# Attention and FP4 FFN block: another path for the last batch's softmax sums, and FFN scales, splits and units at other slots

## The edit

In the head, the nine transposes of the FFN weights go to three slots instead of one, their copies to the last of these, and the input's powers of two from slot 18 to 26; the first maxima are split before the first input is rounded. Layer norm statistics and root steps of the first batches go to other slots. In the batches, the FFN scales go from slots 12 and 22 to 20 and 24, the powers of two from 14 and 26 to 22 and 29 (in the last batch 19 and 21, 20 and 23). The second gate goes from slot 6 to 8, the second up from 8 to 10. GpSimd splits Q ahead of the last maxima, and takes the first half's quotient and rounding behind all four hidden products. At the end, the first half of the heads gets its inverses through DRAM while the batch still runs; for the second half TensorE transposes the raw context, VectorE inverts the sums there and spreads them, TensorE transposes them back, and VectorE multiplies and adds; the last hidden transposes go to three banks, scT[0], scT[1] and misc.

```diff
@@ -50,9 +50,9 @@
 SLOTS = H * TT // 2
 EARLY = 6
 GROUPS = (slice(0, TT), slice(TT, 2 * TT), slice(2 * TT, EARLY * TT), slice(EARLY * TT, NB * TT))
-STAT_SLOTS = (4, 9, 20, 23, 25, 26, 30)
+STAT_SLOTS = (18, 20, 21, 23, 25, 29, 30)
 ROOT_BATCH = 3
-ROOT_SLOTS = (4, 8, 9, 10, 12, 14, 16, 18, 20, 21, 23, 25, 26, 27, 30, 31)
+ROOT_SLOTS = (4, 10, 12, 13, 14, 16, 18, 20, 21, 23, 25, 26, 27, 29, 30, 31)
 ROOT_STEPS = len(ROOT_SLOTS)
 ROOT = (2.0 ** 63.5) * 0.9715
 TILES = H * TT
@@ -74,15 +74,16 @@
 
 LAG = 16
 LAST_SCORES = SLOTS - LAG
-WEIGHTS = 22
+WEIGHTS = (20, 22, 24)
 UNITS = {0: ("xqT", 0, 0), 2: ("gate", 0, 0), 4: ("up", 0, 0), 5: ("mT", 0, 1),
-         6: ("gate", 0, 1), 7: ("xnT", 2, 0), 8: ("up", 0, 1), 9: ("k", 2, 0), 11: ("q", 2, 0),
+         7: ("xnT", 2, 0), 8: ("gate", 0, 1), 10: ("up", 0, 1), 9: ("k", 2, 0), 11: ("q", 2, 0),
          12: ("gate", 0, 2), 13: ("mT", 0, 2), 14: ("up", 0, 2), 15: ("v", 2, 0),
          16: ("gate", 0, 3), 17: ("qrot", 2, 0), 18: ("up", 0, 3), 19: ("hT", -1, 0),
          20: ("hT", -1, 1), 21: ("mT", 0, 3), 22: ("hT", -1, 2), 27: ("out", -1, 0),
          29: ("mT", 1, 0)}
 FIRST_UNITS = {13: ("xnT", 2, 0), 15: ("k", 2, 0), 19: ("q", 2, 0), 23: ("v", 2, 0), 29: ("mT", 1, 0)}
 DOWN = (23, 24, 25)
+HIDDEN_SCALES, HIDDEN_MAGIC = ((20, 24), (19, 21)), ((22, 29), (20, 23))
 PLACES = [0, 1, 3, 7, 6, 4, 2, 5]
 
 ORDER = (("T", 0), ("s", -1), ("T", 1), ("u", 0), ("c", 0), ("u", 1),
...
@@ -311,6 +319,10 @@
         def in_sc(b, e):
 
             return last_batch(b) and e >= 2 * (LAST_SCORES + 2)
+
+        def hidden_place(b, k):
+
+            return (scT[:, 0, :], scT[:, 1, :], misc[:, :])[k] if last_batch(b) else misc[:, :]
 
         def transposed(b, e):
 
@@ -430,13 +442,13 @@
                     load_q(i + 1, 1 - par, 0)
                     sp.wait_ge(s_kw, 3 * 16 * (i + 2))
                     load_k(sp, i + 1, 1 - par, 0)
-                if "O" in st:
+                if "O" in st and i < NB:
                     gather_sums(sp, i - 1, 1)
                 if "B" in st:
                     load_q(i + 1, 1 - par, 1)
                 if "C" in st:
                     load_max(i, par, 1)
-                if "O" in st:
+                if "O" in st and i < NB:
                     sp.wait_ge(s_drec, i)
                     gate(sp, s_rep, 16 * (i - 1))
                     for gp in range(2):
...
@@ -459,9 +471,17 @@
                         store_k(i + 2, j)
                 if "C" in st:
                     gather_sums(sp, i, 0)
-                    load_max(i, par, 3)
                 if "A" in st:
                     store_q(i + 2)
+                if "C" in st:
+                    load_max(i, par, 3)
+                if i == NB - 1:
+                    sp.wait_ge(s_drec, NB)
+                    sp.wait_ge(s_rep, 16 * i)
+                    sp.dma_start(d_scr[:, 0, :], drec[0:64, :]).then_inc(s_dw, 16)
+                    sp.wait_ge(s_dw, 2 * 16 * i + 16)
+                    sp.wait_ge(s_ctxn, i)
+                    sp.dma_start(rep[:, :], repeated(d_scr, 0, 16, S, S, HD)).then_inc(s_rep, 16)
                 if "O" in st:
                     sp.wait_ge(taken["out"], i)
                     sp.dma_start(out[i - 1], ob[:, :]).then_inc(s_out, 16)
@@ -480,17 +500,17 @@
         def _(pe):
             pe.wait_ge(s_eye, 16)
 
-            def transpose_weights():
-
-                pe.wait_ge(s_wlate, 16 * 3)
-                pe.wait_ge(s_wq, 9)
-                for k, (r, n) in enumerate(FCH):
-                    nc.tensor.transpose(scT[:, 0, r:r + n], wf[0:n, k * P:k * P + P], ident[0:n, 0:n])
-                    nc.tensor.transpose(scT[:, 1, r:r + n], wf[0:n, (3 + k) * P:(4 + k) * P],
-                                        ident[0:n, 0:n])
-                    last = nc.tensor.transpose(cps[0:n, k * P:k * P + P],
-                                               wf[:, 6 * P + r:6 * P + r + n], ident[:, :])
-                last.then_inc(s_wT, 1)
+            def transpose_weights(k):
+
+                if k == 0:
+                    pe.wait_ge(s_wlate, 16 * 3)
+                    pe.wait_ge(s_wq, 9)
+                r, n = FCH[k]
+                nc.tensor.transpose(scT[:, 0, r:r + n], wf[0:n, k * P:k * P + P], ident[0:n, 0:n])
+                nc.tensor.transpose(scT[:, 1, r:r + n], wf[0:n, (3 + k) * P:(4 + k) * P],
+                                    ident[0:n, 0:n])
+                nc.tensor.transpose(cps[0:n, k * P:k * P + P],
+                                    wf[:, 6 * P + r:6 * P + r + n], ident[:, :]).then_inc(s_wT, 1)
 
             def unit(u, par):
                 kind, b, k = u
@@ -545,8 +565,8 @@
                         pe.wait_ge(s_hq, 2 * b + 2)
                     r, n = FCH[k]
                     for t in range(TT):
...
+                                                   hh[:, par, t, r:r + n], ident[:, :])
                     return last
                 pe.wait_ge(s_ctxn, b + 1)
                 for t in range(TT):
@@ -601,14 +621,40 @@
                                             tile_position=(0, 32 * j))
                 last.then_inc(s_pv, 1)
 
+            def finish(b, par):
+
+                context(b, par, SLOTS // 2 - 1)
+                for k in range(2):
+                    unit(("hT", b, k), par).then_inc(ready["hT"], 1)
+                pe.wait_ge(s_ctx, 2 * b + 2)
+                for t in range(TT):
+                    last = nc.tensor.transpose(sc[:, 0, t * P:t * P + P], craw[:, 1, t * P:t * P + P],
+                                               ident[:, :])
+                last.then_inc(s_tail, 1)
+                pe.wait_ge(taken["out"], b)
+                unit(("hT", b, 2), par).then_inc(ready["hT"], 1)
+                pe.wait_ge(s_inv, 2)
+                for t in range(TT):
+                    last = nc.tensor.transpose(sc[:, 1, t * P:t * P + P],
+                                               invs[:, 8 * t:8 * t + 8, :].rearrange("p a c -> p (a c)"),
+                                               ident[:, :])
+                last.then_inc(s_turn, 1)
+                pe.wait_ge(taken["hT"], 3 * b + 3)
+                for c in range(3):
+                    down(b, c)
+                unit(("out", b, 0), par).then_inc(ready["out"], 1)
+
             def body(i, par, st):
+                if i == NB:
+                    finish(i - 1, 1 - par)
+                    return
                 us = units(i, st)
                 prev = before(i)
                 if "C" in st and "O" not in st:
                     pe.wait_ge(s_wTc, 3)
                 for n in range(0, SLOTS, 2):
-                    if "W" in st and n == WEIGHTS:
-                        transpose_weights()
+                    if "W" in st and n in WEIGHTS:
+                        transpose_weights(WEIGHTS.index(n))
                     for what, k in LAST_ORDER if ended(i, n) else ORDER:
                         if what == "T" and "C" in st:
                             scoresT(i, par, 2 * n + k)
...
@@ -706,9 +752,10 @@
             def body(i, par, st):
                 us = units(i, st)
                 for n in range(SLOTS):
-                    if "W" in st and n == WEIGHTS:
+                    if "W" in st and n == WEIGHTS[0]:
                         deviation(2)
                         nc.scalar.activation(warm[:, :], eps[:, :], ACT.Exp)
+                    if "W" in st and n == WEIGHTS[2]:
                         copy_weights()
                     if "C" in st and (n % 2 == 0 or ended(i, n)):
                         exponential(i, 2 * n)
@@ -896,6 +943,26 @@
                     gate(dve, s_cm, 2 * b)
                     gate(dve, s_dsum, 16 * 2 * b)
                 nc.vector.tensor_copy(craw[:, gp, :], cps[:, :]).then_inc(s_ctx, 1)
+
+            def invert_first(b):
+
+                dve.wait_ge(s_dsum, 16 * (2 * b + 1))
+                dve.wait_ge(s_dw, 2 * 16 * b)
+                nc.vector.reciprocal(drec[0:64, :], dsum[0:64, :]).then_inc(s_drec, 1)
+
+            def scale_last(b):
+
+                dve.wait_ge(s_tail, 1)
+                nc.vector.reciprocal(inv[:, :], sc[:, 0, :].rearrange("p (n c) -> p n c", c=16)[:, :, 0]
+                                     ).then_inc(s_inv, 1)
+                dve.wait_ge(s_inv, 1)
+                nc.vector.tensor_copy(invs[:, :, :], each(inv[:, :])).then_inc(s_inv, 1)
+                dve.wait_ge(s_turn, 1)
+                dve.wait_ge(s_cm, 2 * b + 2)
+                nc.vector.tensor_tensor(cm[:, 1, :], cm[:, 1, :], sc[:, 1, :], ALU.mult).then_inc(s_scaled, 1)
+                dve.wait_ge(s_scaled, 1)
+                dve.wait_ge(s_first, 1)
+                nc.vector.tensor_tensor(ctxn[:, :], ctxn[:, :], cm[:, 1, :], ALU.add).then_inc(s_ctxn, 1)
 
             def hidden_scales(b, half, par):
                 n = 2 * FF // QB
@@ -977,18 +1044,22 @@
                         root_step(ROOT_SLOTS.index(n))
                     if n == 2 and "A" in st and i != -1:
```

(54 more changed lines are left out.)

## What the kernel has to compute

```python
xn = layernorm(x)                                   # x: (16, 512, 128)
q, k, v = xn @ Wq.T + bq, xn @ Wk.T + bk, xn @ Wv.T + bv   # 16, 4 and 4 heads of 8
q, k = rope(q), rope(k)
ctx = softmax(q @ k.T / sqrt(8)) @ v                # per head, 512 x 512 scores
attn = ctx @ Wo.T + bo

def fp4(a):                                         # blocks of 16 along the last axis
    scale = max(max(abs(a)) / 6, 1e-12)
    return nearest(a / scale, [0, .5, 1, 1.5, 2, 3, 4, 6]) * scale
g, u = fp4(xn) @ fp4(w_gate).T, fp4(xn) @ fp4(w_up).T      # 352 hidden features
h = silu(g) * u
out = x + attn + fp4(h) @ fp4(w_down).T
```

## Baseline

| what | value |
|---|---|
| median of 3 runs | 1020.05 us |
| the profiled execution | 1019.65 us, span of its records 1017.9 us |
| TensorE (PE) busy | 977.0 us, 96% |
| VectorE (DVE) busy | 863.8 us, 85% |
| ScalarE (ACT) busy | 701.6 us, 69% |
| GpSimd (POOL) busy | 649.0 us, 64% |
| chain that ended last | PE 74%, DVE 17%, issue 3%, ACT 3%, DMA 1% |

### Its profile

One profiled execution on the slowest core, in us unless ns is written; L12 is line 12 of the kernel. 1 busy time (PEld: TensorE's weight loads), 2 busy tenths in 40 slices (PEclk: granted clock), 3 DMA queues, 4 the chain that ended last, 5 costly groups with the idle time before them and its releaser, 6 DMA issues.

```text
span 1017.9 us, 17028 instructions
## 1 busy us (share of the span) xinstructions
PE 977.0 (96%) x5691; PEld 368.6 (36%) x5691; DVE 863.8 (85%) x1233; ACT 701.6 (69%) x1371; POOL 649.0 (64%) x937
## 2 busy tenths in 40 slices
PE   3799999999999999999999999999999999999996
PEld 1232333343333434333343433434343343434333
DVE  7879998989989798988979898897888989788861
ACT  1167776767777676777767677676767767687783
POOL 5748486584856758486684848659484774946253
PEclk8589999999999999999999999999999999999999
DMA  5520111102011120211112011110201212020000
GB/s 166 158 70 27 49 44 57 56 29 72 17 57 57 45 68 19 70 29 58 57 43 66 23 57 42 57 57 29 79 18 50 56 50 64 28 72 3 14 14 34
DMA packets 41322, 52.47 MB, mean 52 GB/s; under 512 B 19217, under 2 KB 26002, under 8 KB 41234
## 3 DMA queue, kind: packets, MB, share of 16 engines
q1 hardware_dynamic: 40610, 50.49, 15.9%
q10 hardware_dynamic: 624, 0.89, 0.3%
HBM read 33.53 MB, written 12.58 MB: 45 GB/s over the span
## 4 chain that ended last, share of the span: by engine, by line
PE 74%; DVE 17%; issue 3%; ACT 3%; DMA 1%; POOL 1%; POOLq 0%; SPq 0%; ACTq 0%; DVEq 0%
PE cps L598 21%; PE scT L586 18%; PE sc L573 16%; DVE negm L834 10%; PE misc L540 6%; PE misc L562 5%; PE misc L548 2%; ACT probs L703 2%; PE misc L553 2%; PE misc L510 1%; DVE hst L906 1%; DVE gt L870 1%; DVE hmag L785 1%; PE misc L504 1%; ACT hT L691 1%
## 5 line engine op out<-in xcount | busy, mean ns | idle before, releaser
L834 DVE TENSOR_REDUCE negm<-sc 128x2 f32<-128x1024 f32 x512 | 608.1, 1215 | 105.5 <-PE sc L573 99.3
L703 ACT ACTIVATE probs<-scT 128x512 f32<-128x512 f32 x996 | 541.7, 595 | 197.2 <-PE scT L586 191.9
L586 PE MATMUL scT<-Q,K 75*128 75x512 bf16 x996 | 382.5, 384 | 3.6 <-ACT probs L703 2.5
L573 PE MATMUL sc<-K,Q 72*128 72x512 bf16 x1024 | 355.9, 387 | 10.3 <-DVE negm L834 8.1
L598 PE MATMUL cps<-probs,V 128*32 128x512 f32 x2048 | 273.6, 606 | 0.5 <-ACT probs L703 0.5
L586 PEld LDWEIGHTS scT<-Q,K 75*128 75x128 bf16 x996 | 97.4, 98 | 262.6 <-ACT probs L703 189.7
L573 PEld LDWEIGHTS sc<-K,Q 72*128 72x128 bf16 x1024 | 100.5, 99 | 99.1 <-DVE negm L834 32.5
L1065 POOL TENSOR_TENSOR hh<-gt,up 128x352 f32<-128x352 f32 x64 | 58.8, 929 | 65.5 <-DVE gt L870 53.8
L1054 POOL TENSOR_TENSOR hh<-hh,hmag 128x704 f32<-128x704 f32 x32 | 53.8, 1680 | 52.0 <-DVE hmag L789 51.8
L1016 POOL TENSOR_SCALAR mp<-negm 128x16 bf16<-128x16 f32 x64 | 18.6, 290 | 92.6 <-DVE negm L834 92.6
L598 PEld LDWEIGHTS cps<-probs,V 128*32 128x32 f32 x2048 | 40.3, 108 | 91.2 <-ACT probs L703 56.4
(11 more groups left out here) (129 smaller groups left out, 1023.2 us busy)
## 6 DMA issues: line engine op xcount, KB each, us to landing
Q<-q_scr SPq DMA_DIRECT2D x64, 288.0 KB
q_scr<-qp SPq DMA_DIRECT2D x48, 128.0 KB, 1.7
K<-k_scr SPq DMA_DIRECT2D x90, 48.0 KB
x_all<-x SPq DMA_DIRECT2D x16, 256.0 KB, 6.8
rep<-d_scr SPq DMA_DIRECT2D x16, 256.0 KB, 3.4
out<-ob SPq DMA_DIRECT2D x16, 256.0 KB, 2.0
qs<-qc SPq DMA_DIRECT2D x15, 160.0 KB, 2.3
k_scr<-kp SPq DMA_DIRECT2D x48, 32.0 KB
```

The costliest lines, as they stand in the source:

```text
L573: nc.tensor.matmul(sc[:, q % NS, :], Q[0:KC, par, h, t * P:t * P + P], K[0:KC, par, h // GH, :], start=True, stop=True).then_inc(s_sc, 1)
L586: nc.tensor.matmul(transposed(b, e), K[0:KM, par, g, c * P:c * P + P], Q[0:KM, par, GH * g + j, :], start=True, stop=True).then_inc(s_scT, 1)
L703: nc.scalar.activation(probs[:, e % NP, :], transposed(b, e), ACT.Exp, scale=SCALE).then_inc(s_exp, 1)
L834: nc.vector.tensor_reduce(negm[:, g, col:col + 2], sc[:, q % NS:q % NS + 2, :], AX.X, ALU.max, negate=True).then_inc(s_max, 1)
```

## Forecast, written ahead of the run

TensorE was taken to bound the middle, so gains had to come from the ends and first batches: end 4.0, head 1.2, last batch 1, first batches 1, middle 1.2, sum 8.4 us, giving 1011.6 us, range 1006 to 1016.

## On the chip

New time over old: 1.004, so close to no change.

The changed kernel takes 1024.5 us (median of 7 runs, 1022.4 to 1025.27), against 1020.03 us for the kernel before in the same runs: ratio 1.004, 95% interval 1.0028 to 1.0051. It is slower by 0.4%. The span of the profiled execution grew from 1017.9 to 1023.0 us.

A forecast was written before the change was run, and what follows sets the result against it.

The forecast's parts named there:

- The step that failed: Middle batches: TensorE, busy 59.59 of 60 us, is the bound; moving VectorE and GpSimd work wins tenths of a microsecond per batch.
- The middle: Middle batches: scales and powers of two out of slots 12 and 14 shorten VectorE's lag at slot 16; 1.2 us won.
- The first batches: First three batches: statistics in later slots return about 1 us of TensorE's extra idling.
- The end: Context to output projection: transposes replace the sums' round trip through DRAM, so the projection starts near 1009.5; 4.0 us won.
- the estimated 0.95 us for reciprocal and copy: At the end, between the transposes and those back: time for VectorE's reciprocal and spreading copy, 0.95 us.
- The head: Start of the kernel: nine weight transposes in three pieces of 0.6 us hold TensorE less; about 1.2 us won.
- The last batch: Last batch: the first half's scales move behind the last score maxima, off the chain; about 1 us won.
- The rival that was named: Each batch: GpSimd's first quotient too late for slot 22, TensorE loses some 0.8 us; about 1026 us; slower given 0.07.
- The second gate and up: Middle batches: up 1 behind k in slot 10 costs back some of the gain at slot 16; no separate size.

## Looking back

### Why the prediction was wrong

**The outcome.** A gain of 8.4 us was forecast, to 1011.6 us; the changed kernel took 1024.5, 0.4% slower than before. The main cause is VectorE's FFN work (scales and powers of two of the hidden values), moved from slots 12, 14, 22 and 26 of a batch to 20, 22, 24 and 29. With that work alone put back (and GpSimd's and SyncE's order, which belong to it) the kernel took 1012.66 us, 11.8 us less. In the changed kernel TensorE waits 20.6 us for score maxima; with the FFN work back it waits 8.3, and 8.1 before the change. It shows no such growth in waits for GpSimd or for transfers, so the loss reaches TensorE through VectorE. No run put VectorE's slots back without GpSimd's order, so how much of VectorE's lateness comes from the slots alone is not shown.

**The step that failed** is the first one: TensorE bounds the middle, so VectorE's and GpSimd's work that is only moved to other slots can win tenths of a microsecond per batch, and a loss through VectorE was put at nothing. A busy share of 59.59 of 60 us tells nothing of VectorE's slack slot by slot. The context steps do, one in each pair of slots. In a middle batch of the kernel before (batch 8) they follow each other after 3.35 to 4.79 us, but after 2.94 from slot 28 to 30, where TensorE has little beside scores and context; two maxima of 1.2 us each leave VectorE half a microsecond there. The powers of two of the second half (about 1 us) went from slot 26 to just this place, slot 29. In batch 0, which has no hidden transposes, down and output projections of a batch before, the steps from slot 18 to 24 and from 26 to 28 are as short (2.88 to 3.00 us), and in the kernel before VectorE already holds the chain from 93.20 to 106.67 us, in its second half. There went the work of the first half, about 2.7 us (0.88 + 0.19 + 0.18 + 0.43 for the scales, 0.52 + 0.53 for the powers of two).

**The middle, forecast as 1.2 us won (0.1 us a batch, which is twelve of the sixteen batches), lost.** The reason given, that VectorE's lag at slot 16 shrinks, held: slots 3 to 19 win 0.47 us a batch. But slots 19 to 3 lose 0.68, since the powers of two in slot 29 put the maxima behind them off by 1 us. That is 0.21 us a batch, 1.9 us from batch 4 to 13, and another 1.4 us up to the last maximum.

**The first batches, forecast as 1 us won by statistics in later slots, lost most.** From slot 17 of batch 0 to the start of batch 4 the kernel falls back by 9.7 us. Three things meet there.

- Two kinds of late work. With the FFN work back and the statistics still late, batch 0 still falls back by 4.3 us from slot 17 on (6.1 in the changed kernel), with the clock at the lower level for 6.8 us; this run left the second gate and up and one GpSimd order moved too. With the statistics back and the FFN work still late (1021.61 us) it falls back by 7.3 us in the trace, with 10.2 us at the lower level. So in batch 0 either is enough for a fall. With only head, last batch and end changed it loses nothing. A gain as forecast shows behind batch 0: with the FFN work back the kernel wins 1.6 us from the start of batch 1 to slot 17 of batch 3.
- VectorE's scale operations stand behind GpSimd's instructions: they take 34.7 us in the whole run, 14.2 before, which is more than all the growth of VectorE's busy time (19.6 us).
- The clock of TensorE is at the lower level for 3.4 us twice in the changed kernel, behind stretches of 3.40 us in which TensorE was busy 0.99 and 2.25. An estimate of the loss is half of 3.4 us, 1.7 us each time.

With the work still late but the scales clear of GpSimd (13.1 us), the fall from slot 17 of batch 0 to slot 17 of batch 3 was 1.6 us instead of 8.0 in the one execution traced. Yet that kernel took 1031.43 us, since it put work still later, lost 4.1 us up to the start of batch 4 and 0.7 us in every middle batch. This suggests that standing and clock weigh in the early loss and the lateness itself in the steady one; the shares were not separated.

**The end was right.** 4.0 us forecast from two rounds of transposes in place of the trip through DRAM; from the last context copy to the output projection it is now 5.3 us instead of 9.7, and from the last maximum to the end 4.1 us less. Of its terms the estimated 0.95 us for reciprocal and copy was too low: they took 1.3.

**The head was right in kind and too small.** 1.2 us forecast for weight transposes in three pieces; batch 0 starts 3.2 us earlier, with 12 maxima in a row that TensorE no longer holds up. With head, last batch and end alone changed it is 1.9 us, and 2.0 stay through every batch to the last. The head's other moves went along, so the share of the transposes is not known.

**The last batch was right:** 1 us forecast, 0.8 us measured with head, last batch and end alone (from 2.0 to 2.8 us ahead). These three parts alone took 1011.62 us.

**The rival that was named** (GpSimd, with Q's split ahead, delivers the first quotient too late for slot 22, 1026 us) came near the time by luck, not by its mechanism: VectorE's powers of two waited for GpSimd's quotients three times in the run, 9.0 us, and as long (8.6 us) with the FFN work back, at 1012.66 us. **The second gate and up** did next to nothing: with them alone back the kernel took 1023.75 us.

### What to carry to other kernels

Before moving work of an engine to other slots, count that engine's own time against the bottleneck's in the very slots that receive it; the average busy share hides that the slots with little TensorE work are the ones where the other engine has no slack. Here a microsecond of VectorE's work cost no time between two context steps 3.87 us apart (slot 26) and about 0.7 us a batch between two that are 2.94 apart (slot 29). So side work belongs where the bottleneck has most to do, even if something waits a little there, and two moves that each use up the same slack have to be counted together. Orders that several engines share (here a split on GpSimd and the queue that stores it) move together or not at all: half of such a move took 1151.03 us where the whole took 1012.66.

### What the runs showed of the hardware

A small VectorE instruction can last as long as GpSimd's. The 128x44 scale took 0.19 us alone and 1.34 us when it began 0.09 us after a GpSimd product of 1.39 us, and it ended 0.04 us after that product; the block maxima just before the scales (a reduction, 0.83 to 0.88 us) and the reciprocals behind them (0.43 us) never lengthened, though 29 of 32 and 13 of 32 in the changed kernel ran beside GpSimd instructions for nearly all of their time. This agrees with the Trainium skill, page "SBUF — State Buffer", section "Who interferes with whom": a tensor_scalar of VectorE in its two-port mode and a GpSimd instruction exclude each other for the whole instruction, whichever comes first, and a reduction doesn't contend. Here GpSimd came first; no row shows the other order. Values 8 bytes apart instead of 4 did not end it (21.9 us against 22.0).

A gap in TensorE's work cost more than itself: behind 3.40 us with 0.99 busy, in which no single gap was over 1.6 us, its granted clock was 0.52 for 3.4 us, and the eight context records of a step took 1.87 us on the chain instead of 0.99.
